# A two-layer graph network on one core: VectorE writes the second layer's bias into PSUM, the edge records and zeros leave in parts, and one more iteration stands ahead of the columns

## The chip, the cores and the metric

The kernel runs on one core of one Trainium2 chip. The metric is device time in microseconds (us), the median of several executions. Profiles are of one execution each, so a sum made from a profile is made against that execution's own time.

## What is computed

The reference adds to `x` (100000 nodes, 256 features, f32) the output of two graph layers and normalises each row:

```
def sage(x, src, dst, Wl, bl, Wr):
    agg  = segment_sum(x[src], dst);  cnt = segment_sum(1, dst)
    out  = (agg / max(cnt, 1)) @ Wl.T + bl + x @ Wr.T
    return out / max(norm(out), 1e-12)
h = sage(relu(sage(x, ..W1..)), ..W2..);  result = layernorm(x + h)
```

There are 125000 edges, sorted by `dst`: every node has a loop to itself, and 25000 edges are real ones. A node with nothing but its loop has mean equal to itself, so its layer is `x @ (Wl + Wr).T + b`, a plain dense product. Only nodes that receive a real edge need gathers.

## The kernel before

**Dense sweep.** Line 465 and its neighbours (`loops`) run 65 iterations of six steps (`k` = 0 to 5), each over two groups of 128 rows. For one step TensorE (PE) does the first layer into `ps_z1a` or `ps_z1b` (one bf16 matmul of `ones3` with `bias3` that starts the bank, L684, then eight f32 matmuls in the profile's count, L687), the second layer of the step before into `ps_z2a` or `ps_z2b` in the same form, and four transposes of the hidden rows into `ps_hT` (L723). ScalarE (ACT) takes squares, square roots, the ReLU and the copy of `ps_hT` to `hT`. VectorE (DVE) makes the inverse norms (L192, L195), adds `x` to the scaled second layer (L1047), takes the layer norm's statistics (L1052, L1056) and applies them (L1064, L1067). SyncE (SP) issues loads and stores of 512 KB in one queue. Each engine works in program order and waits on semaphores. The two `ps_z2` banks alternate: `layer_2` of step `u` may write the bank that `residual` of step `u - 1` has read, which it knows by `y_made`.

**What is added to the sweep.** The iterations come in an order written by hand:

- 5 iterations (`EARLY`) in which DVE also does one piece of edge work per step (`prepare`): it builds `record`, six numbers for each of 977 edges per partition, ready at `n == 22`, and the number of blocks `nb` at `n == 27`.
- Then `np` iterations, here 10, in which DVE picks out eight listed edges per partition at a time (`passes`, L1114 and L1118).
- One iteration (`between`): at `k == 0` DVE makes the indices of the first block (`keys(0)`), and GpSimd (POOL) gathers the records at those indices from DRAM; at `k == 4` DVE waits for them and makes the indices of `x` rows, which POOL then gathers.
- Then 28 iterations that each carry one block of eight columns of 128 edge rows: DVE sums (L212 to L233), ACT takes means, PE transposes them (`ps_colT`) and multiplies (`ps_col`), ACT stores. The first starts right behind `between`; the last column's end overlaps one more iteration.
- The rest of the 65 iterations are plain ones, "free" below. Ahead of the last one nothing but POOL's look-ups of `redirect` goes on beside them.

The first-column iteration needs gathers at its first step:

```
SUM = {0: (0, 1), 1: (2,), 2: (3,), 3: (4, 5), 4: (6,), 5: (7,)}
TURN = {1: 0, 3: 2, 4: 4, 6: 6}
MULTIPLY = {2: 0, 4: 2, 5: 4, 7: 6}
```

These tables say in which step a block's columns are summed on DVE, transposed and multiplied on PE (7 is step 1 of the next iteration).

**Records and zeros.** `record` goes to DRAM as one transfer in SP's queue behind the fifth iteration's transfers (L546). POOL fills unused rows of `h_all` with zeros: four rounds of eight transfers, with one wait behind each round (L619). POOL gathers nothing until both are done.

**Start.** ACT issues the loads of the first layer's two weights, the two biases and the second layer's weights. DVE adds the first layer's weights, then splits the bias in three bf16 parts (L892 to L894), and ACT copies these with six small transfers into `bias3` (L752), for which PE waits.

**Second layer of the columns.** After the sweep another block of the program, the last fifth of the time, works the columns' second layer. The change doesn't touch it.

Of the kernel before, what the change touches and what calls it, by code (L numbers as in the profile page):

```python
# [12 lines left out]
P = 128  # L13
# [22 lines left out]
EARLY = 5  # L36
SPREAD = 26
# [95 lines left out]
def edge_buffers(nc, stack, v):  # L133

    def sb(name, shape, dt=F32):
# [12 lines left out]
        "ramp": sb("ramp", [RP, N // RP], I32), "f_num": sb("f_num", [P, 1], I32),  # L148
# [191 lines left out]
def dense_and_first(nc, stack, v, b):  # L340
# [10 lines left out]
    def pb(name):  # L351
# [20 lines left out]
        sem, ("hT_made", "hT_copied", "z2_made", "z2_squared", "z2_normed"))  # L372
    z1_rooted, z1_step, z2_rooted, z2_step = map(sem, ("z1_rooted", "z1_step", "z2_rooted", "z2_step"))
# [12 lines left out]
    diag, onesf, ramp, f_num = (edges[n] for n in ("diag", "onesf", "ramp", "f_num"))  # L386
# [33 lines left out]
    def counts(eng):  # L420
        eng.wait_ge(nb_known, 1)
        nb = eng.value_load(v["nb_i"][0:1, 0:1], min_val=1, max_val=MAXB)
        n1 = eng.value_load(v["nb_i"][0:1, 5:6], min_val=0, max_val=TRI - 6 - EARLY) + 1
# [3 lines left out]
    def loops(eng, step, finale=None, prepare=None, passes=None, between=None, block_end=None, alone=None):  # L427

        for i in range(EARLY):
            for k in range(PAIRS):  # L430
                step(i, k, early=i == 0)
                if prepare:
                    prepare(PAIRS * i + k)
        nb, n1, np = counts(eng)
        with eng.Fori(0, np) as i:
            for k in range(PAIRS):
                step(i + EARLY, k)
# [53 lines left out]
    with nc.Block() as block:  # L491
        @block.sync
        def _(sp):
# [54 lines left out]
            with sp.Fori(0, np + 1) as i:  # L548
                with_columns(i + EARLY, None, None)
            np = np + EARLY  # L550
# [27 lines left out]
        def _(pool):  # L578
# [23 lines left out]

            pool.wait_ge(f_ready, 1)
# [10 lines left out]
            with pool.If(nb < end):  # L614
                with pool.Fori(0, end - nb) as i:
# [4 lines left out]
                    alone_wait(pool, filled, 16 * CB * i + 16 * CB, v["mark"])  # L620
            alone_wait(pool, record_out, 16, v["mark"])
# [46 lines left out]
        def _(pe):  # L668
# [5 lines left out]
            pe.wait_ge(bias_in, 16 * 6)  # L674
# [8 lines left out]
            def layer(z, aT, w, number, made):  # L683
                te.matmul(z[:], ones3[:], bias3[:, number], start=True, stop=False)  # L684
                for r in range(2):
                    for h in range(H):
                        last = te.matmul(z[:, r, :], aT[:, r, h, :], w[:, h, :], start=False, stop=(r == 1 and h == H - 1))  # L687
                last.then_inc(made, 1)

            def layer_2(i, k, par):  # L690
# [6 lines left out]
                layer(ps_z2[par], hT, W["w2s_sb"], 1, z2_made)  # L697

            def step(i, k, now=None, before=None, early=False, total=None):
# [805 lines left out]
```

## Time and profile before

| | us |
|---|---|
| Median of three runs | 2939.5 (2936.55 to 2941.17) |
| Profiled execution | 2936.1, of which the span of the trace is 2934.2 |
| Granted TensorE clock over the span | 0.987 of full speed |
| PE busy | 2778.1 (95%) |
| DVE busy | 2335.5 (80%) |
| ACT busy | 2172.3 (74%) |
| POOL busy | 1610.7 (55%) |
| Matmuls of L687 into `ps_z2a`, `ps_z2b` | 1568 and 1560, which is 391 steps of eight |

The rows below are read so: a time line begins with the start in us from the span's start and the length, then engine, source line, operation, output and input, and in brackets how long the engine stood idle just before and who released it. "x8" behind a line means that eight instructions are merged in it. "ACTq" and "POOLq" are the engines' issue of a transfer, which is not counted as busy. A row of a stretch gives the stretch and the busy us of PE, PE's weight loads, DVE, ACT and POOL, then clock, DMA share and GB/s.

### The profile page before, as it was taken

Reading aid. Unit: us, or ns where it says so; the run is one execution under the profiler, and the core shown is the slowest. Engines: PE = TensorE matmul, PEld = TensorE weight load, DVE = VectorE, ACT = ScalarE, POOL = GpSimd, SP = SyncE. Lnnn points to the kernel's source line nnn. Section 1 sums busy time; section 2 is a strip of 40 time slices with the busy share of each in tenths; the row PEclk is TensorE's granted clock in tenths of the full one; section 3 lists DMA queues with packets and bytes.
Section 4 is the critical chain, followed back from the end, with each engine's and each line's share of the span. In section 5 each row is a group of like instructions: output and inputs, shape, how many; then the busy total and the mean of one; then the engine's idle time right before and its main releaser. Section 6 shows DMA issues by size and latency. Waiting matters only on the chain. (4 is left out here: it accounts for less than half of the span.)

```text
span 2934.2 us, 66142 instructions
## 1 busy us (share of the span) xinstructions
PE 2778.1 (95%) x14458; PEld 2335.5 (80%) x14458; DVE 2335.5 (80%) x9171; ACT 2172.3 (74%) x8065; POOL 1610.7 (55%) x1687
## 2 busy tenths in 40 slices
PE   7989998999999999999999999999999699888887
PEld 6767776888888888888888888888888577777775
DVE  6979997777777777777777777777777699899997
ACT  5667775777777777777777777777777477777776
POOL 1020003777777777777777765545510277777776
PEclk9999999999999999999999999999999899999999
DMA  5676666677777777777777767767777456666664
GB/s 192 222 282 217 224 213 206 220 243 238 245 235 233 245 235 235 243 236 238 242 233 241 236 213 256 244 240 247 240 246 241 153 157 187 191 191 188 193 190 126
DMA packets 310481, 649.95 MB, mean 222 GB/s; under 512 B 64368, under 2 KB 180944, under 8 KB 310300
## 3 DMA queue, kind: packets, MB, share of 16 engines
q1 hardware_dynamic: 210480, 502.67, 49.7%
q0 software_dynamic: 66432, 116.14, 14.9%
q10 hardware_dynamic: 33516, 30.56, 3.0%
q8 instruction: 18, 0.29, 0.0%
q14 instruction: 35, 0.29, 0.0%
HBM read 354.97 MB, written 300.98 MB: 224 GB/s over the span
## 5 line engine op out<-in xcount | busy, mean ns | idle before, releaser
L626 POOL DMA_INDIRECT got<-edge_records,e_idx x232 | 232.6, 1003 | 333.2 <-DVE e_idx L994 263.2
L687 PE MATMUL ps_z1a<-w1s_sb,xT_tile 128*128 128x256 f32 x1568 | 373.9, 382 | 0.0
L687 PE MATMUL ps_z1b<-w1s_sb,xT_tile 128*128 128x256 f32 x1560 | 372.2, 382 | 0.0
L687 PE MATMUL ps_z2a<-w2s_sb,hT 128*128 128x256 f32 x1568 | 370.8, 379 | 0.0
L687 PE MATMUL ps_z2b<-w2s_sb,hT 128*128 128x256 f32 x1560 | 369.5, 380 | 0.0
L1259 POOL DMA_INDIRECT gathered<-h_all,get_idx x224 | 224.0, 1000 | 231.1 <-DVE get_idx L1432 162.4
L687 PEld LDWEIGHTS ps_z2a<-w2s_sb,hT 128*128 128x128 f32 x1568 | 299.1, 191 | 54.3 <-issue 0.3
L687 PEld LDWEIGHTS ps_z2b<-w2s_sb,hT 128*128 128x128 f32 x1560 | 297.8, 191 | 54.0 <-issue 0.3
L299 ACT ACTIVATE col_junk<-ps_col 128x256 bf16<-128x256 f32 x450 | 168.0, 379 | 221.2 <-PE ps_col L290 189.1
L687 PEld LDWEIGHTS ps_z1a<-w1s_sb,xT_tile 128*128 128x128 f32 x1568 | 300.5, 192 | 38.3
L687 PEld LDWEIGHTS ps_z1b<-w1s_sb,xT_tile 128*128 128x128 f32 x1560 | 299.3, 192 | 38.4 <-issue 0.3
L1052 DVE BATCH_NORM_STATS2 stats<-o_tile 128x6 f32<-128x256 f32 x782 | 294.4, 418 | 13.4
L1067 DVE TENSOR_SCALAR o_tile<-o_tile,mv,rstd 128x256 f32<-128x256 f32 x782 | 292.3, 416 | 14.4
L639 POOL DMA_INDIRECT gathered<-x,src_i x224 | 216.6, 967 | 125.8 <-PE ps_colT L272 61.5
L1265 POOL DMA_INDIRECT out<-col_out,put_idx x224 | 237.5, 1060 | 84.6 <-issue 63.3
L643 POOL DMA_INDIRECT redirect<-slot_i,put_i x224 | 231.1, 1032 | 68.3 <-issue 65.5
L270 PE MATMUL ps_colT<-ident,mean 128*128 128x128 f32 x900 | 179.5, 282 | 90.9 <-ACT mean L262 90.8
L660 POOL DMA_INDIRECT r_got<-redirect,r_idx x224 | 213.7, 954 | 85.1 <-issue 62.6
L641 POOL DMA_INDIRECT own<-x,dst_i x224 | 216.1, 965 | 69.5 <-issue 68.3
L723 PE MATMUL ps_hT<-ident,h_tile 128*128 128x128 f32 x1564 | 238.5, 275 | 9.7 <-ACT h_tile L817 8.4
L192 DVE RECIPROCAL q<-rt 128x2 f32<-128x2 f32 x782 | 125.5, 160 | 149.9 <-ACT rt L771 85.9
L808 ACT COPY hT<-ps_hT 128x512 f32<-128x512 f32 x391 | 223.8, 572 | 26.9 <-issue 13.9
(177 smaller groups left out, 7027.1 us busy)
## 6 DMA issues: line engine op xcount, KB each, us to landing
xT_tile<-xT SPq DMA_DIRECT2D x195, 512.0 KB, 5.1
x_tile<-x SPq DMA_DIRECT2D x195, 512.0 KB
h_all<-h_tile SPq DMA_DIRECT2D x195, 512.0 KB, 5.9
out<-o_tile SPq DMA_DIRECT2D x195, 512.0 KB
self_x<-own ACTq DMA_DIRECT2D x225, 128.0 KB
h_all<-col_out SPq DMA_DIRECT2D x225, 128.0 KB
own<-h_all SPq DMA_DIRECT2D x225, 128.0 KB
x_own<-self_x SPq DMA_DIRECT2D x225, 128.0 KB
```

The lines of the kernel that those rows point to most:

```text
L626: nc.gpsimd.indirect_dma_start(got[:, q, :], None, v["recs"], bass.IndirectOffsetOnAxis(v["e_idx"][:, q:q + 1], 0)).then_inc(rec_got, 16)
L639: nc.gpsimd.indirect_dma_start(b["gathered"][:, q, 0:D], None, x, bass.IndirectOffsetOnAxis(v["src_i"][:, q:q + 1], 0)).then_inc(s["gather ...
L641: nc.gpsimd.indirect_dma_start(b["own"][:, q, 0:D], None, x, bass.IndirectOffsetOnAxis(v["dst_i"][:, q:q + 1], 0)).then_inc(s["own"][q], 16)
L643: nc.gpsimd.indirect_dma_start(v["redirect"], bass.IndirectOffsetOnAxis(v["put_i"][:, q:q + 1], 0), v["slot_i"][:, q:q + 1], None, bounds_ ...
L660: nc.gpsimd.indirect_dma_start(r_got[:, q:q + 1], None, v["redirect"], bass.IndirectOffsetOnAxis(r_idx[:, q:q + 1], 0)).then_inc(r_found, 16)
L687: last = te.matmul(z[:, r, :], aT[:, r, h, :], w[:, h, :], start=False, stop=(r == 1 and h == H - 1))
L723: last = te.transpose(ps_hT[:, r, h * P:(h + 1) * P], ht[k // 2][:, 2 * (k % 2) + r, h * P:(h + 1) * P], ident[:])
L808: se.copy(hT[:].rearrange("p r h c -> p (r h c)"), ps_hT[:].rearrange("p r c -> p (r c)")).then_inc(hT_copied, 1)
L1052: last = ve.bn_stats(stats[:, r, :], ot[t][:, j + r, :])
L1067: last = ve.tensor_scalar(ot[t][:, j + r, :], ot[t][:, j + r, :], mv[:, par, r, 0:1], rstd[:, r:r + 1], ALU.subtract, ALU.mult)
L1259: nc.gpsimd.indirect_dma_start(b["gathered"][:, q, 0:D], None, table, bass.IndirectOffsetOnAxis(get_idx[j // HB][:, q % HB:q % HB + 1], 0) ...
L1265: nc.gpsimd.indirect_dma_start(out, bass.IndirectOffsetOnAxis(put_idx[j // HB][:, q % HB:q % HB + 1], 0), b["col_out"][:, q, :], None, bou ...
```

## The change

Five edits stand in it together.

1. **Seeding.** In `residual`, behind the statistics, DVE copies `bias2` (the second bias on all partitions, for two groups of rows) into the `ps_z2` bank that it has just read, and says so with `z2_free`. `layer_2` leaves out its bias matmul and adds onto what is in the bank. The first 15 iterations, and the first step of the iteration behind the passes, still use the matmul; there DVE only steps `z2_free`.
2. **One more iteration** without columns stands behind `between` and ahead of the first block. The total stays 65, so one plain iteration fewer follows the blocks.
3. **Records** leave on POOL's queue in eight parts (`PARTS`) of 122 or 123 edges each, with a wait behind each; SP's transfer is gone.
4. **Zeros** are waited for after every transfer.
5. **Start.** The bias loads come first, DVE splits the bias ahead of adding the first weights, two transfers replace six. `ramp`, a table of numbers that the start stores to DRAM, now lies in the memory of `record`, so DVE waits for that store before it writes `record`; a load of `bias2` is added.

```
+            act.dma_start(bias[0:1, 0:D], v["b1"].rearrange("(o d) -> o d", o=1)).then_inc(bias_read, 16)
+            act.dma_start(bias[0:1, D:2 * D], v["b2"].rearrange("(o d) -> o d", o=1)).then_inc(bias_read, 16)
             act.dma_start(W["w1l_sb"][:], v["w1l"].rearrange("(h k) n -> k h n", k=P)).then_inc(w1_read, 16)
...
-            for part in range(3):
-                for r in range(2):
-                    act.dma_start(bias3[part:part + 1, :, r, :],
-                                  bpart[0:1, part, :].rearrange("o (l n) -> o l n", l=2)).then_inc(bias_in, 16)
+            for r in range(2):
+                act.dma_start(bias3[0:3, :, r, :],
+                              bpart[0:1].rearrange("o t (l n) -> o t l n", l=2)).then_inc(bias_in, 16)
+            act.dma_start(bias2[:], bass.AP(v["b2"].tensor, 0, [[0, P], [0, 2], [1, D]])).then_inc(bias2_in, 16)
...
         for k in range(PAIRS):
-            step(np, k)
+            step(np, k, seeded=1)
             if between:
                 between(k)
+        np = np + 1
+        for k in range(PAIRS):
+            step(np, k)
...
-            sp.wait_ge(record_ready, 1)
-            sp.dma_start(recs.rearrange("(p e) r -> p (e r)", p=P), record[:].rearrange("p e r -> p (e r)")).then_inc(record_out, 16)
...
+            pool.wait_ge(record_ready, 1)
+            for part in range(PARTS):
+                at = slice(part * EPR // PARTS, (part + 1) * EPR // PARTS)
+                pool.dma_start(recs.rearrange("(p e) r -> p e r", p=P)[:, at, :], record[:, at, :]).then_inc(record_out, 16)
+                alone_wait(pool, record_out, 16 * part + 16, v["mark"])
+
             pool.wait_ge(f_ready, 1)
...
                         pool.dma_start(h_all[bass.ds(at, P), :], zeros[:]).then_inc(filled, 16)
-                    alone_wait(pool, filled, 16 * CB * i + 16 * CB, v["mark"])
-            alone_wait(pool, record_out, 16, v["mark"])
+                        alone_wait(pool, filled, 16 * CB * i + 16 * q + 16, v["mark"])
...
-            def layer(z, aT, w, number, made):
-                te.matmul(z[:], ones3[:], bias3[:, number], start=True, stop=False)
+            def layer(z, aT, w, number, made, seeded=False):
+                if not seeded:
+                    te.matmul(z[:], ones3[:], bias3[:, number], start=True, stop=False)
...
                 pe.wait_ge(hT_copied, u)
-                pe.wait_ge(y_made, u)
+                pe.wait_ge(z2_free, u)
...
                     last = ve.bn_stats(stats[:, r, :], ot[t][:, j + r, :])
                 last.then_inc(y_stats, 1)
+                if seeded:
+                    ve.tensor_copy(ps_z2[par][:], bias2[:]).then_inc(z2_free, 1)
+                else:
+                    dve.sem_inc(z2_free, 1)
                 alone_wait(dve, y_stats, u + 1, v["mark"])
```

PE's order in the loop of free iterations, a bit more than one step (names: z1 and z2 are the layers' banks, the instruction without a layer's name is the bias matmul). Before:

```order
459 L684 MATMUL ps_z1b<-bias,ones 128x512
460 L687 MATMUL ps_z1b<-w1s_sb,xT_tile 128x256 x4
461 L693 REGISTER_ALU
462 L684 MATMUL ps_z2b<-bias,ones 128x512
463 L687 MATMUL ps_z2b<-w2s_sb,hT 128x256 x4
464 L718 REGISTER_ALU
465 L723 MATMUL ps_hT<-ident,h_tile 128x128 x4
```

PE in the same place of the changed kernel:

```order
468 L695 MATMUL ps_z1b<-bias,ones 128x512
469 L698 MATMUL ps_z1b<-w1s_sb,xT_tile 128x256 x4
470 L705 REGISTER_ALU
471 L698 MATMUL ps_z2b<-w2s_sb,hT 128x256 x4
472 L730 REGISTER_ALU
473 L735 MATMUL ps_hT<-ident,h_tile 128x128 x4
```

The bias matmul ahead of the second layer is gone, the one ahead of the first layer stays.

DVE's order in the same loop, from the residual to the next step's norm. Before:

```order
857 L1047 SCALAR_TENSOR_TENSOR o_tile<-ps_z2a,rn,x_tile 128x256 x2
858 L1052 BN_STATS stats<-o_tile 128x6 x2
859 L1056 BN_AGGR mv<-stats 128x2 x2
860 L1064 RECIPROCAL rstd<-rt 128x2
861 L1067 TENSOR_SCALAR o_tile<-o_tile,mv,rstd 128x256 x2
```

DVE in the changed kernel:

```order
951 L1061 SCALAR_TENSOR_TENSOR o_tile<-ps_z2a,rn,x_tile 128x256 x2
952 L1066 BN_STATS stats<-o_tile 128x6 x2
953 L1069 COPY ps_z2a<-bias 128x512
954 L1074 BN_AGGR mv<-stats 128x2 x2
955 L1082 RECIPROCAL rstd<-rt 128x2
956 L1085 TENSOR_SCALAR o_tile<-o_tile,mv,rstd 128x256 x2
```

One copy of 128x512 stands between the statistics and their aggregation.

## Rows read from the trace of the kernel before

**Rows 1.** Busy time by stretch: column blocks, then free iterations.

```profile
1000.00:1200.00 200.00, 200.00 (x1076) 172.65 (x1074) 154.31 (x631) 155.79 (x582) 145.28 (x146) 1.00 0.73 239
2100.00:2200.00 100.00, 100.00 (x513) 85.84 (x512) 75.50 (x302) 78.83 (x325) 24.48 (x31) 1.00 0.71 243
```

**Rows 2.** PE in order of time, one step of a free iteration.

```profile
2052.36 0.60 PE L723 MATMUL ps_hT<-ident,h_tile 128*128 128x128 f32 x4
...
2054.74 0.38 PE L684 MATMUL ps_z2b<-bias,ones 128*128 128x512 bf16 x1
2054.95 1.89 PE L687 MATMUL ps_z2b<-w2s_sb,hT 128*128 128x256 f32 x8
2056.68 0.60 PE L723 MATMUL ps_hT<-ident,h_tile 128*128 128x128 f32 x4
```

**Rows 3.** DVE in order of time, one step of the same iteration.

```profile
2057.99 0.17 DVE L192 RECIPROCAL q<-rt 128x2 f32<-128x2 f32 x1 [0.59 <-ACT rt L771]
...
2060.20 0.25 DVE L1056 BATCH_NORM_AGGREGATE mv<-stats 128x2 f32<-128x6 f32 x2 [0.15 <-DVE stats L1052]
...
2062.31 0.17 DVE L192 RECIPROCAL q<-rt 128x2 f32<-128x2 f32 x1 [0.76 <-ACT rt L771]
```

**Rows 4.** Groups by form, DVE, 0 to 200 us: busy us, mean ns | idle.

```profile
L889 DVE TENSOR_TENSOR w1s_sb<-w1l_sb,w1r_sb 128x512 f32<-128x512 f32 x1 | 0.7, 691 | 3.9 <-DMA w1r_sb<-w1r 3.9
L906 DVE CAST src_f<-src_ints 128x978 f32<-128x978 int32 x1 | 0.7, 661 | 0.0
```

**Rows 5.** DVE, ACT and PE in order of time, steps 2 and 3 of a block.

```profile
1002.18 0.15 DVE L192 RECIPROCAL col_q<-col_rt 128x2 f32<-128x2 f32 x1
1002.64 0.84 ACT L792 ACTIVATE col_out<-ps_col,col_rn 128x256 f32<-128x256 f32 x2 [0.17 <-DVE col_rn L195]
1003.55 1.07 ACT L279 COPY colT<-ps_colT 128x512 f32<-128x512 f32 x2
1004.83 0.27 PE L288 MATMUL ps_col<-bias,ones 128*128 128x256 bf16 x1
1008.50 0.60 PE L723 MATMUL ps_hT<-ident,h_tile 128*128 128x128 f32 x4
1013.70 0.60 PE L723 MATMUL ps_hT<-ident,h_tile 128*128 128x128 f32 x4
```

**Rows 6.** DVE and PE in order of time, the first block's first steps.

```profile
500.23 0.49 DVE L212 SCALAR_TENSOR_TENSOR acc<-acc,cur,gathered 128x257 f32<-128x257 f32 x1 [7.52 <-DMA gathered<-x,src_i]
490.04 0.66 PE L723 MATMUL ps_hT<-ident,h_tile 128*128 128x128 f32 x4 [0.60 <-ACT h_tile L817]
502.30 0.69 PE L270 MATMUL ps_colT<-ident,mean 128*128 128x128 f32 x2 [7.57 <-ACT mean L262]
522.96 0.60 PE L723 MATMUL ps_hT<-ident,h_tile 128*128 128x128 f32 x4
```

**Rows 7.** Transfers (KB, us to landing), then PE, DVE and POOL in order of time.

```profile
edge_records<-record SPq DMA_DIRECT2D x1, 2931.0 KB, 12.7
h_all<-zeros POOLq DMA_DIRECT2D x32, 128.0 KB, 5.3
...
195.65 0.61 PE L684 MATMUL ps_z1a<-bias,ones 128*128 128x512 bf16 x1 [9.07 <-DMA xT_tile<-xT]
129.14 1.92 DVE L948 TENSOR_TENSOR pos<-record 128x977 f32<-128x977 f32 x1
467.89 1.02 POOL L626 DMA_INDIRECT got<-edge_records,e_idx  x1 [255.29 <-DVE e_idx L994]
```

**Rows 8.** DVE, ACT's issues and PE in order of time, the start.

```profile
6.72 0.41 DVE L892 CAST bpart<-bias 1x512 bf16<-1x512 f32 x1
9.55 3.69 ACTq L752 DMA_DIRECT2D bias<-bpart  x6
17.67 0.58 PE L684 MATMUL ps_z1a<-bias,ones 128*128 128x512 bf16 x1 [17.67 <-DMA bias<-bpart]
```

More of the change, by code:

```diff
@@ L385, in dense_and_first @@
     f_has, f_tmp, l_has, l_dst = (edges[n] for n in ("f_has", "f_tmp", "l_has", "l_dst"))
[L386 removed]
+    diag, onesf, f_num = (edges[n] for n in ("diag", "onesf", "f_num"))
+    ramp = record[0:RP].rearrange("p e r -> p (e r)")[:, 0:N // RP].bitcast(I32)
     bias, bpart, zeros = (edges[n] for n in ("bias", "bpart", "zeros"))
@@ L430, in loops @@
             for k in range(PAIRS):
-                step(i, k, early=i == 0)
+                step(i, k, early=i == 0, seeded=0)
                 if prepare:
@@ L436, in loops @@
             for k in range(PAIRS):
-                step(i + EARLY, k)
+                step(i + EARLY, k, seeded=0)
                 if passes:
@@ L681, in layer_1, with layer_2, step @@
                 layer(ps_z1[k % 2], xTt[t][:, j:j + 2], W["w1s_sb"], 0, z1_made)
-            def layer(z, aT, w, number, made):
-                te.matmul(z[:], ones3[:], bias3[:, number], start=True, stop=False)
+            def layer(z, aT, w, number, made, seeded=False):
+                if not seeded:
+                    te.matmul(z[:], ones3[:], bias3[:, number], start=True, stop=False)
                 for r in range(2):
                     for h in range(H):
-                        last = te.matmul(z[:, r, :], aT[:, r, h, :], w[:, h, :], start=False, stop=(r == 1 and h == H - 1))
+                        last = te.matmul(z[:, r, :], aT[:, r, h, :], w[:, h, :], start=False, stop=(r == 1 and h == H - 1),
+                                         skip_group_check=seeded)
                 last.then_inc(made, 1)
-            def layer_2(i, k, par):
+            def layer_2(i, k, par, seeded=True):
                 u = PAIRS * i + k
                 pe.wait_ge(hT_copied, u)
-                pe.wait_ge(y_made, u)
+                pe.wait_ge(z2_free, u)
                 if isinstance(u, int) and u == 1:
                     pe.wait_ge(w2_ready, 1)
-                layer(ps_z2[par], hT, W["w2s_sb"], 1, z2_made)
-            def step(i, k, now=None, before=None, early=False, total=None):
+                layer(ps_z2[par], hT, W["w2s_sb"], 1, z2_made, seeded)
+            def step(i, k, now=None, before=None, early=False, total=None, seeded=2):
                 u = PAIRS * i + k
@@ L704, in step @@
                     layer_1(i + 1, 0)
-                delayed(pe, i, k, 1, early, lambda: layer_2(i, k, (k + 1) % 2))
+                delayed(pe, i, k, 1, early, lambda: layer_2(i, k, (k + 1) % 2, bool(seeded) and not (seeded == 1 and k == 0)))
                 for block, j in beside(MULTIPLY, k, now, before):
@@ L808, in copy_hT, with step @@
                 se.copy(hT[:].rearrange("p r h c -> p (r h c)"), ps_hT[:].rearrange("p r c -> p (r c)")).then_inc(hT_copied, 1)
-            def step(i, k, now=None, before=None, early=False, total=None):
+            def step(i, k, now=None, before=None, early=False, total=None, seeded=2):
                 u = PAIRS * i + k
@@ L870, in _ @@
         def _(dve):
-            for one in (z2_step, z2_normed, y_made, y_stats, y_aggr):
+            for one in (z2_step, z2_normed, z2_free, y_made, y_stats, y_aggr):
                 dve.sem_inc(one, 2)
@@ L1074, in norm_1, with step @@
                 inverse_norm(nc, dve, rt1, q1, rn1, z1_step, u + 1, z1_normed)
-            def step(i, k, now=None, before=None, early=False, total=None):
+            def step(i, k, now=None, before=None, early=False, total=None, seeded=2):
                 u = PAIRS * i + k
```

27 lines of the change are left out of this document (15 added, 12 removed).

## The prediction

> **What bounds the kernel now.** I read the busy time by stretch first. In the column blocks and in the free iterations PE is busy in every one of the 200 and 100 us, DVE for 77% and 75%, at a granted clock of 1.00 [rows 1]. The waits say the same: no wait of PE in those stretches is worth a row. So from the first block to the last free iteration a shorter PE step shortens the kernel, as long as DVE, ACT and POOL still fit in it. Then I read where PE stands still outside of these stretches, and three places matter: the start, where it waits for the bias until 17.67 [rows 8]; 9.07 us for a load of `xT` at 186 to 196 [rows 7]; and the first block, whose gathers land late [rows 6]. The edits aim at one each, so the sum has four terms.
>
> **Seeding, PE's side.** In a free step the bias matmul starts at 2054.74 and the products at 2054.95, so it holds PE for 0.21 us (its listed 0.38 overlaps the next); from `ps_hT` to `ps_hT` a step is 4.32 [rows 2]. The second layer is worked 391 times (3128 matmuls in eights, in the table ahead). The 15 early and pass iterations hold 89 of them, and one more is unseeded: 301 lose their bias matmul, at 0.2133 each (the distance by the pattern of rows 2, 0.21 to 0.22) 64 us. The wait for `hT` stood ahead of the bias matmul and now stands ahead of the products, so its distance from the end of the last second layer stays as it is.
>
> **Seeding, DVE's side.** The copy of 128x512 f32 into PSUM is not in the trace. Upper end: the two-input add of 128x512 took 0.69. Lower end: a one-source op on 978 elements took 0.66, by length about 0.36 for 512 [rows 4]. I take 0.6, nearer the add, because the add has the very shape. The copy fills the 0.15 that DVE waits for its own statistics, so the net is about 0.45, at most 0.54.
>
> The Trainium skill, "VectorE: DVE Perf Modes", section "Why PSUM operands drop a tier", says that an f32 operand in PSUM allows one element a cycle and not the double rate. That would rule out the 0.36, which the double-rate cast of rows 4 suggests; by the page the free iterations come out alike and a block some 0.1 us longer. The trace has no DVE write of this kind into PSUM.
>
> Free step: DVE goes from one norm at 2057.99 to the next at 2062.31 with 0.76 of waiting for ACT [rows 3], so it works 3.56 of the 4.32. With 0.45 more that is 4.01, with 0.54 it is 4.10. PE's new step is 4.32 - 0.21 = 4.11. It fits, with next to nothing left. The step before had only 0.59 of waiting, and would be over by up to 0.2; DVE catches up in the next. I give back 3 us for all free iterations.
>
> Block: DVE has more room on the whole (23% of a 7.35 us step is 1.7), but not everywhere. At step 2 it has come from the long step 0 without a rest, and ACT waits 0.17 for its `col_rn`; ACT's first copy of `colT`, half of the pair that starts at 1003.55, is done near 1004.1, and PE needs it at 1004.83 [rows 5]. So 0.7 us are left there. PE comes up to 3 x 0.21 earlier, since three second layers stand between that point and the last place where PE led, and DVE one or two copies later, part of which its earlier idle takes. That leaves a PE wait of 0 to 0.5; I take 0.1 to 0.2 in each of 28 blocks, 4 us. Seeding: 64 - 3 - 4 = 57 us.
>
> **One more iteration.** DVE's first sum waited 7.52 for the gather and started at 500.23. PE's transposes waited 7.57 behind it, and from the `ps_hT` at 490.04 to that at 522.96 two steps took 32.9 us [rows 6]. What they should take: step 1 of the first block is a free step and two columns' transposes, like step 3 of a later block, 1013.70 - 1008.50 = 5.20; step 2 is a free step and the products, 4.32 + (1008.50 - 1004.83) = 7.99 [rows 2, 5]. So 13.2 would do, and 19.7 is lost. With six steps between, about 25 us, the first sum comes near 514 of the old time, and all gathers of the first columns have landed (the first at 500, and POOL's next ones come every 4 us against a column or two per 5 to 8 us step). The whole 19.7 goes. What is late next: nothing that I see; POOL's look-ups behind the blocks end near 2150 and the sweep near 2300, so the 26 us by which they move are free. The iteration itself costs nothing, since the total stays 65.
>
> **Records and zeros.** The record transfer is 2931 KB in one piece and took 12.7 us; the `xT` load behind it in SP's queue came late and PE waited 9.07. The bias matmul after it took 0.61 instead of 0.38, so PE restarted at the lower clock [rows 2, 7], and the pass behind it is drawn out: I count 1.5 for it. In eight parts of 366 KB, in another queue and from 131 us on, when PE's loads are in the air anyway, no part can hold a load for more than about an eighth of 12.7. I take 10.5 off. POOL must be through before the first record gather: it stood idle 255.29 us ahead of 467.89, and now gets the records as well, from 131 (the end of L948) on [rows 7]. Bounds for its work: 40 transfers, each at least 1 us; at most 12.7 for a part and 5.3 + 0.6 for a zero, 102 + 189 = 291 us. There are 337 less some 15 us that the earlier gains take. It is in time even at the upper end.
>
> A page speaks against cutting: the Trainium skill, "DMA: Bandwidth & Descriptors", section "Anatomy of one DMA", gives each transfer issued by GpSimd a fixed 2.0 us beside its bytes. By it the 36 added waits would cost POOL some 70 us, and 40 transfers about 120 with their issue. It changes no term here, because the rows above leave more than that; were POOL on the path, it would be the rival below.
>
> **Start.** The bias split began at 6.72 only because DVE waited for the weights ahead of it; six issues then took 3.69 from 9.55, and PE started 4.4 after the last [rows 8]. With two issues (1.2 us) the end of issue moves up 2.5, and the split can start as soon as two 1 KB loads have landed, 0 to 3 us earlier. 2.5 to 5.5: I take 4.5.
>
> **Sum.** 57 + 19.7 + 10.5 + 4.5 = 92 us. From the profiled execution, 2936.1, that is 2844. The median of the runs shown is 3.4 above that execution, so the forecast is 2847 against 2939.5.
>
> **The rivals.**
> DVE becomes the bound (0.14). If the copy costs 1.0 instead of 0.6, a free step of DVE is 4.41 against PE's 4.11, which gives the seeding back in the free iterations and more (some 125 steps at 0.3, 38 us), and a block loses another 0.5, 14 us. For: 4.01 against 4.11 is thin. Against: no DVE op of this length in the trace took over 0.69. Seeding is then worth about 5: 2847 + 52 = 2899. At 0.8 it is 4.21, 12 us back: 2859.
> The transfers keep PE waiting (0.12). Parts and zeros are still 7 MB beside the sweep, and the stall at 186 comes back in small pieces or the first block still starts late: 10 to 15 us of the terms are lost, 2860. For: zeros in rounds of eight were about when the stall came. Against: they ran before and after it without one.
> POOL is late (0.03), the one that ends slower. POOL works in order: records, zeros, then the first record gather, for which DVE stands at step 4 of `between` and, behind DVE, all engines. There is room for 320 / 40 = 8.0 us per transfer. Over that each further us costs 40. At 10.4 us the whole gain of 92 is gone, at 11 the time is 2967. Against: 5.3 in a round of eight.
> More than I gave (0.12): no stall in blocks, the start at its best, and the loads around the restart come smoother: another 8 to 10 us, 2838.
> The forecast holds the remaining 0.59.
>
> **Numbers.** 8 in 10 from 2833 to 2882: it reaches past the 2859 and the 2860 and leaves out 2899, POOL's case and a tail below. No change that a measurement can tell is within 0.2%, some 6 us; faster than that 0.95, the same 0.015, slower 0.035.
>
> **What would show it.** PE's step in a free iteration 4.11 and its busy time full; DVE's copy near 0.6, no idle of DVE ahead of the aggregation; the first block's `ps_colT` with no wait and step 1 and 2 at 5.0 and 7.8; no PE wait for `xT` near 190; POOL idle for 50 to 250 us ahead of its first record gather; PE's first matmul near 13. A copy over 0.7, or a PE that waits for `z2_free` or for `hT`, would make the prediction wrong, and so would a first record gather without idle ahead of it.

## The result, and the profile after

Timed beside the kernel before on the same chip, the changed kernel takes 2852.96 us (2851.92 to 2854.08, 4 runs) against 2940.34 (2936.55 to 2942.59, 4 runs): a ratio of 0.9704, 95% interval 0.9687 to 0.9721. It is 87 us faster. The forecast was 2847, so the time lies 6 us above it and inside the range.

The profiled execution took 2853.7 with a span of 2851.9, 82.3 less than the span before. The page's busy line and the two stretches that answer to [rows 1]:

```profile
PE 2704.7 (95%) x13987; PEld 2294.4 (80%) x14157; DVE 2474.1 (87%) x9474; ACT 2175.2 (76%) x8065; POOL 1611.1 (56%) x1695
...
1000.00:1200.00 200.00, 198.92 (x1055) 172.94 (x1068) 170.45 (x665) 160.45 (x598) 147.15 (x148) 1.00 0.75 245
2100.00:2200.00 100.00, 99.53 (x503) 87.63 (x511) 91.10 (x341) 82.79 (x340) 23.86 (x29) 1.00 0.75 254
```

PE is still the busy engine (in the free stretch no wait of it is listed; the trace lacks 154 records of the first layer's bias matmul, so PE's sums here are a little low), but DVE went from 77% to 85% in the blocks and from 75% to 91% in the free iterations. One free step, PE and DVE in order of time [rows 2, 3]:

```profile
2100.96 0.60 PE L735 MATMUL ps_hT<-ident,h_tile 128*128 128x128 f32 x4
2103.34 1.89 PE L698 MATMUL ps_z2b<-w2s_sb,hT 128*128 128x256 f32 x8
2105.07 0.60 PE L735 MATMUL ps_hT<-ident,h_tile 128*128 128x128 f32 x4
...
2102.27 0.17 DVE L193 RECIPROCAL q<-rt 128x2 f32<-128x2 f32 x1 [0.17 <-ACT rt L783]
2104.27 0.68 DVE L1069 COPY ps_z2a<-bias 128x512 f32<-128x512 f32 x1
2104.86 0.24 DVE L1074 BATCH_NORM_AGGREGATE mv<-stats 128x2 f32<-128x6 f32 x2
```

No bias matmul stands ahead of the second layer's products, and a step takes 4.11. DVE's copy starts its successor 0.59 later, the aggregation after it has no idle, and of the 0.76 that DVE waited for ACT's root 0.17 is left.

Part of a block, PE in order of time [rows 5]:

```profile
1033.12 0.60 PE L735 MATMUL ps_hT<-ident,h_tile 128*128 128x128 f32 x4
1035.50 1.89 PE L698 MATMUL ps_z2b<-w2s_sb,hT 128*128 128x256 f32 x8
1037.51 0.28 PE L289 MATMUL ps_col<-bias,ones 128*128 128x256 bf16 x1
1041.19 0.60 PE L735 MATMUL ps_hT<-ident,h_tile 128*128 128x128 f32 x4
```

Eight products hold PE for 1.73 (from 2103.34 to 2105.07 above), so after the second layer's it could have gone on at 1037.23; it goes on at 1037.51. This step takes 8.07 where the one without the wait takes 7.78. A block, from one `ps_hT` to the same one of the next block, is 43.22 instead of 44.13 (six bias matmuls of 0.2133 would make 42.85).

The start, the restart of PE at the passes' loop, the load of `xT`, the transfers (KB, median us to landing over the first 600 us) and POOL's first record gather [rows 7, 8]:

```profile
14.60 0.58 PE L695 MATMUL ps_z1a<-bias,ones 128*128 128x512 bf16 x1 [14.60 <-DMA bias<-bpart]
159.54 3.62 PE L698 MATMUL ps_z1b<-w1s_sb,xT_tile 128*128 128x256 f32 x8 [4.46 <-DVEq L1071]
184.01 1.89 PE L698 MATMUL ps_z1a<-w1s_sb,xT_tile 128*128 128x256 f32 x8 [0.44 <-DMA xT_tile<-xT]
...
h_all<-zeros POOLq DMA_DIRECT2D x32, 128.0 KB, 3.7
edge_records<-record POOLq DMA_DIRECT2D x7, 366.0 KB, 5.8
...
456.76 1.01 POOL L636 DMA_INDIRECT got<-edge_records,e_idx  x1 [130.65 <-DVE e_idx L1008]
```

PE starts at 14.60 instead of 17.67, the wait of 9.07 near 190 is 0.44, and POOL is ready 130.65 ahead of its first record gather.

**Where the 82.3 us came from.** The two programs do the same sweep steps in another order, so I counted PE's `ps_hT` transposes and set the same step of both beside each other. Us between the marks, in the profiled executions:

| from, to | before | after | difference |
|---|---|---|---|
| start of the trace to the first `ps_hT` | 25.39 | 21.97 | -3.4 |
| 89 steps on (the passes' last) | 432.36 | 424.33 | -8.0 |
| to step 3 of the third block (after: six steps more, 24.66 taken off) | 158.78 | 143.04 | -15.7 |
| to the last product of the sweep (after: six steps fewer, 24.66 added) | 1679.6 | 1628.6 | -51.0 |
| second layer of the columns | 638.1 | 634.0 | -4.1 |

The third line holds 21 seeded steps, but seeding brought nothing there: the kernel without it (experiment 1) takes 141.2 by the same count (167.13, less six steps of 4.32), and the kernel with seeding but without the added iteration takes 159.1, as long as the kernel before. So the third line is the added iteration's, and seeding's gain lies in the fourth.

### The profile page after: what moved, and what is told of

It reads as the page before. It is cut to its first block and busy times, and to the rows that moved or that the text cites. A ratio compares the mean times of both kernels' runs of the same rounds, so it can differ in the third digit from the quotient of the medians.

```text
span 2851.9 us, 65820 instructions
## 1 busy us (share of the span) xinstructions
PE 2704.7 (95%) x13987; PEld 2294.4 (80%) x14157; DVE 2474.1 (87%) x9474; ACT 2175.2 (76%) x8065; POOL 1611.1 (56%) x1695
## 5 line engine op out<-in xcount | busy, mean ns | idle before, releaser
L636 POOL DMA_INDIRECT got<-edge_records,e_idx x232 | 222.0, 957 | 208.8 <-DVE e_idx L1008 138.7
L649 POOL DMA_INDIRECT gathered<-x,src_i x224 | 223.2, 996 | 110.0 <-PE ps_colT L273 53.3
L1283 POOL DMA_INDIRECT out<-col_out,put_idx x224 | 231.7, 1034 | 85.5 <-issue 65.8
L651 POOL DMA_INDIRECT own<-x,dst_i x224 | 223.6, 998 | 69.5 <-issue 68.9
L280 ACT COPY colT<-ps_colT 128x512 f32<-128x512 f32 x450 | 239.1, 587 | 0.0
```

Source lines behind the costliest of these rows:

```text
L280: se.copy(b["colT"][buf][:], b["ps_colT"][buf][:]).then_inc(s["copied"], 1)
L636: nc.gpsimd.indirect_dma_start(got[:, q, :], None, v["recs"], bass.IndirectOffsetOnAxis(v["e_idx"][:, q:q + 1], 0)).then_inc(rec_got, 16)
L649: nc.gpsimd.indirect_dma_start(b["gathered"][:, q, 0:D], None, x, bass.IndirectOffsetOnAxis(v["src_i"][:, q:q + 1], 0)).then_inc(s["gather ...
L651: nc.gpsimd.indirect_dma_start(b["own"][:, q, 0:D], None, x, bass.IndirectOffsetOnAxis(v["dst_i"][:, q:q + 1], 0)).then_inc(s["own"][q], 16)
L1283: nc.gpsimd.indirect_dma_start(out, bass.IndirectOffsetOnAxis(put_idx[j // HB][:, q % HB:q % HB + 1], 0), b["col_out"][:, q, :], None, bou ...
```

## The experiments

All were timed in three rounds beside the kernel before, whose median was 2938.0 to 2941.1 in these batches. "First `ps_hT`" and "tail" (the second layer of the columns) are read from each profile.

**1. Each part undone by itself.** No seeding, so the bias matmul stands in every step:

```
-                if seeded:
-                    ve.tensor_copy(ps_z2[par][:], bias2[:]).then_inc(z2_free, 1)
-                else:
-                    dve.sem_inc(z2_free, 1)
+                dve.sem_inc(z2_free, 1)
```

> The changed kernel with the bias matmul back in every second-layer step and no copy on VectorE; all other edits stay. Theory (PE sets the pace behind the passes, 301 steps of 0.2133 us, less what DVE's load costs): 53 to 57 us slower than the changed kernel, so about 2908; a free step of PE back at 4.32 and a block at 44.1. If the first block's remaining waits come from the added copies on DVE, they vanish here and the loss is only about 48. Rival (part of the gain of seeding sits in the start of the first block): the loss is over 60.

Measured: 2904.65 (2901.9 to 2906.13), ratio 0.9884 (0.9867 to 0.9900), 51.7 above the changed kernel. The sweep ends 53.4 later, and 2.2 of that stood there at the first `ps_hT` (24.14) already, whose instructions the edit leaves alone. Seeding is worth 51, under the 53 to 57 expected and the 57 of the prediction.

Without the added iteration:

```
             if between:
                 between(k)
-        np = np + 1
-        for k in range(PAIRS):
-            step(np, k)
```

> The changed kernel without the added iteration; seeding, parts and start stay. Theory: the first block starts at once behind the iteration that makes its indices, DVE's first sum waits 7 to 8 us for the gather, PE's transposes as long, and PE restarts at the lower clock. The traces put the net worth of the iteration at 12 us, not the 19.7 predicted, so 2865. Rival (the 19.7 was right, and the 7.6 lost at the first block belong to other edits that stay here too): 2872.

Measured: 2878.54 (2876.52 to 2880.86), ratio 0.9797 (0.9781 to 0.9814), 25.6 above. Both numbers missed. The first block waits as before; PE in order of time:

```profile
496.67 0.69 PE L271 MATMUL ps_colT<-ident,mean 128*128 128x128 f32 x2 [9.09 <-ACT mean L263]
507.65 3.75 PE L695 MATMUL ps_z2b<-w2s_sb,hT 128*128 128x256 f32 x8 [4.40 <-DVE ps_z2b L1066]
```

The two waits cost 15.96 - 4.98 and 16.67 - 7.78 in their steps, 19.9 together, which is the 19.7 of the prediction over again. At the end of the sweep this kernel is 20.3 late; 2.9 of that it had at its first `ps_hT` (24.89), with the very instructions of the changed kernel ahead of it, so the iteration moves the sweep by 17.4. The traces without seeding agree: 158.8 in the kernel before and 141.2 in the one without seeding, 17.6. The other 5.1 are in the tail, which the edit doesn't touch (experiment 3).

The record again in one transfer on SP's queue, the zeros as changed:

```
+            sp.wait_ge(record_ready, 1)
+            sp.dma_start(recs.rearrange("(p e) r -> p (e r)", p=P), ...).then_inc(record_out, 16)
```

> The changed kernel with the records again as one transfer of 2931 KB in SP's queue behind the fifth iteration; zeros still one by one. Theory: PE waits again 7 to 9 us for xT near 185 and restarts at the lower clock, 8 to 10 us slower, 2861 to 2863. Rival (the zeros in rounds of eight were needed for the stall too): it is 3 us or less slower.

Measured: 2861.39 (2859.86 to 2864.90), ratio 0.9738 (0.9721 to 0.9754), 8.4 above, as expected, though its profile was 2.1 late at the first `ps_hT` already. PE's wait is back, and the matmuls behind it run at the lower clock (eight in 3.62 instead of 1.89):

```profile
192.15 3.62 PE L695 MATMUL ps_z1a<-w1s_sb,xT_tile 128*128 128x256 f32 x8 [6.90 <-DMA xT_tile<-xT]
```

The zeros again in rounds of eight, the records in parts:

```
-                        alone_wait(pool, filled, 16 * CB * i + 16 * q + 16, v["mark"])
+                    alone_wait(pool, filled, 16 * CB * i + 16 * CB, v["mark"])
```

> The zeros of the record table go out in rounds of eight as before instead of one at a time; the records stay in parts on GpSimd's queue. My theory: what cost PE 9.07 us of waiting for xT in the kernel before was the one large transfer on SP's queue, as records_sp showed (+8.4 us), and the zeros' rounds cost at most 1 us on PE, 2853 to 2854, with POOL through its zeros some 50 to 90 us sooner (before 326). Rival: rounds of eight delay the xT loads that run beside them, 1 wait of 2 to 4 us, 2855 to 2857.

Measured: 2853.46 (2852.70 to 2855.78), ratio 0.9704 (0.9688 to 0.9720), 0.5 above: no difference. With the record in parts, cutting the zeros' rounds did nothing. Whether rounds of eight made PE's wait longer while the record went in one transfer (9.07 in the kernel before, 6.90 with the zeros one by one) no run shows.

The start in its old order (bias split behind the weights' addition, six transfers instead of two):

> The start's order as in the kernel before: the split of the bias ahead of the addition of the first weights, and six transfers of bias parts; the rest as changed. My theory (the start's 4.5 us, of which the profile of the change showed 3.4): PE's first h transposes 3 to 4.5 us later than with the new start, all of it kept to the end, so 2856 to 2857.5. Rival: the start varies by 3 us between executions by itself (22.0 to 24.9 seen), and the gap between the old and new order is below 1 us, 2853 to 2854.

Measured: 2856.39 (2853.53 to 2856.56), ratio 0.9711 (0.9695 to 0.9728), 3.4 above, with the first `ps_hT` at 25.42 instead of 21.97. That is the theory's number, but it is not clear of what else moves the start: the four runs spread by 3, and in the kernels whose start is as changed the first `ps_hT` comes at 21.97 to 24.89. By the latest of these the new order is worth 0.5, by the changed kernel 3.4. The five undone parts add up to 51.7 + 25.6 + 8.4 + 0.5 + 3.4 = 89.6, the whole is 87.4: nearly independent, with up to 5 in a part from starts and tails that its edit doesn't touch.

**2. A second added iteration.** If the gathers of the first block were still late, or collided with the sweep's transfers, six more steps would help.

> The changed kernel with a second added iteration without columns. Theory: in the changed kernel the added iteration runs at a full iteration's rate of loads and stores just when GpSimd gathers for the first block, and the DMA engines are at 0.94 to 0.99 of their time from 485 to 515 us; ACT's two stores of self_x then hold ACT for 2.88 us in their issue, PE waits 1.96 for hT and restarts at the lower clock. With two iterations the gathers are over before the first block starts: no hold of ACT, no wait for hT there, 3 to 5 us faster, 2848 to 2850; the 1.26 us wait for xT near 498 stays. Rival (the hold belongs to the first block's own load, wherever it stands): the same hold 25 us later and no gain.

Measured: 2860.17 (2858.42 to 2861.64), ratio 0.9737 (0.9721 to 0.9753), 7.2 slower than with one. The sweep ends 0.7 sooner; the loss is in the tail, 639.2 instead of 634.0. The first block's second step takes 10.06 with two added iterations too (7.78 is its length in a later block). The DMA engines are 73% to 76% busy around it, not 94% to 98%, and PE waits 0.94 there for DVE's copy, so full DMA engines aren't what makes most of it.

**3. The changed kernel once more.** Nothing edited.

> The changed kernel once more, nothing edited, to separate what belongs to a kernel from what belongs to one execution. In the first profile of it the PE's first h transposes started at 21.97, the sweep's last layer-2 matmul at 2217.5, and 634.0 us of second-layer columns followed; the kernels with single parts undone had starts from 22.36 to 24.89 and tails from 632.8 to 639.2 (by the execution's gathers: VectorE waited 6.4 to 10.3 us for `gathered` in 2400 to 2700). If start and tail belong to the execution, this profile shows another start (22 to 25) or another tail (633 to 640) under the same instructions, and the runs spread by 5 us or more. If they belong to the kernel (where its code and loops fall), both repeat within 1 us and the median is again 2853 within 2 us.

Measured: 2853.54 (2852.52 to 2855.03), ratio 0.9706 (0.9689 to 0.9722). First `ps_hT` at 22.30, tail 634.6: both as in the first profile, within 0.6. So start and tail belong, as far as two profiles of one kernel can say, to the program and not to the execution, though the start moves between programs that begin with the same instructions. Over the profiles the tail goes with one wait, DVE's for a gather, in 2400 to 2700; of the changed kernel and of the one with two added iterations (us in total, times, longest):

```profile
DVE acc L213 <- DMA gathered<-h_all,get_idx: 6.4, 18, 0.6
```

```profile
DVE acc L213 <- DMA gathered<-h_all,get_idx: 10.3, 28, 0.5
```

The kernels with 4.8 to 7.4 us there have tails of 631.9 to 636.0, those with 9.4 to 10.7 (before, without and with two added iterations, and the loaded one below) 638.1 to 641.8. What in a program sets this I couldn't find: the instructions of the tail are the same in all. It stays open, and it is why medians that differ by 5 us are read here by their sweeps.

This profile also settled the first block. The first execution looked as if ACT was to blame: it stood 2.88 us in the issue of two stores while the DMA engines were 94% to 98% busy, and PE then waited 1.96 for its `hT`. In the second execution, the issue took 1.50, and the step was late all the same. PE, then DVE, then ACT, in order of time:

```profile
510.93 0.60 PE L735 MATMUL ps_hT<-ident,h_tile 128*128 128x128 f32 x4
514.84 1.96 PE L698 MATMUL ps_z2b<-w2s_sb,hT 128*128 128x256 f32 x8 [1.36 <-DVE ps_z2b L1069]
517.72 0.28 PE L289 MATMUL ps_col<-bias,ones 128*128 128x256 bf16 x1 [0.92 <-ACT colT L280]
...
506.98 0.48 DVE L213 SCALAR_TENSOR_TENSOR acc<-acc,cur,gathered 128x257 f32<-128x257 f32 x1
509.75 0.16 DVE L1015 COPY coming<-got 128x8 f32<-128x8 f32 x1
512.01 0.16 DVE L193 RECIPROCAL q<-rt 128x2 f32<-128x2 f32 x1
514.01 0.68 DVE L1069 COPY ps_z2b<-bias 128x512 f32<-128x512 f32 x1
514.60 0.24 DVE L1074 BATCH_NORM_AGGREGATE mv<-stats 128x2 f32<-128x6 f32 x2
...
516.17 0.84 ACT L829 ACTIVATE h_tile<-ps_z1a,rn 128x256 f32<-128x256 f32 x2 [2.17 <-DVE rn L196]
```

From 506.98 to 512.01 DVE sums two columns and unpacks the next records almost without a pause, 5.0 us on top of its 4.0 of a free step. In a later block this falls beside steps of 5 and 8.7 us, since PE multiplies the previous block's last columns there; in the first block no such columns exist, PE's two steps are 4.1 and 5.2, and PE comes to `ps_z2b` before DVE has freed it. Its next wait, for `colT`, goes back to DVE too: ACT copies `colT` behind its `h`, which waited 2.17 for DVE's norm. The step takes 10.48 here and from 10.19 to 10.48 in the other kernels that seed as the changed one and have one added iteration (7.78 in later blocks). It follows DVE's work: 9.86 without DVE's copy (7.99 in later blocks), 11.03 with a second instruction of 0.59 behind it (experiment 4). In the first profile it was 11.70, with a wait longer by 0.6 and the lower clock behind it (that stretch, the clock the third number from the end):

```profile
515.00:520.00 5.00, 4.55 (x14) 3.55 (x15) 4.74 (x15) 4.23 (x16) 3.78 (x5) 0.66 0.51 159
```

**4. How near DVE is to the bound.** A second DVE instruction of the copy's shape behind each copy, into a tile that nothing reads:

```
                     ve.tensor_copy(ps_z2[par][:], bias2[:]).then_inc(z2_free, 1)
+                    ve.tensor_tensor(load2[:, par], bias2[:], bias2[:], ALU.add)
```

> The changed kernel with a second VectorE instruction of 128x512 behind every bias copy (into a scratch tile that nothing reads; the result stays), so about 0.6 us more of VectorE per seeded step. It asks how near VectorE is to the bound, my rival of 0.14. In a plain step VectorE needs about 4.0 of 4.11 now: with 0.6 more it must set the pace, 4.43 (by a model of the two engines' order) to 4.6 (3.97 and 0.6), 133 such steps, 43 to 65 us more. In a block (VectorE 85% busy, 36.9 of 43.3 us) 8 x 0.6 = 4.8 still fit on the average, but not in each step: 43.3 to 44.2, up to 25 us over 28 blocks. Together 2896 to 2943. Were VectorE's spare time larger than I say (the copies cheap because something else sets the step), the total would rise by less than 30 us.

Measured: 2951.28 (2950.16 to 2952.38), ratio 1.0037 (1.0023 to 1.0051), 98 us above the changed kernel and 8 beyond the top of what I had expected. DVE, one round of it in a free iteration:

```profile
2057.87 0.68 DVE L1070 COPY ps_z2a<-bias 128x512 f32<-128x512 f32 x1
2058.46 0.68 DVE L1071 TENSOR_TENSOR load<-bias 128x512 bf16<-128x512 f32 x1
2059.05 0.24 DVE L1076 BATCH_NORM_AGGREGATE mv<-stats 128x2 f32<-128x6 f32 x2
```

The added work is 0.59 a step, and a free step grows from 4.11 to 4.57 (36.58 for eight): in 2100 to 2200 DVE waits 1.7 us in all, so DVE sets this pace, and it needs 4.57 - 0.59 = 3.98 of its own in the changed kernel. The spare time is 0.13 us a step; 114 free steps cost 51. A block grows from 43.2 to 44.4 in the mean, 34 us for 28 blocks (44.2 was the most expected), and the tail is 7.8 longer.

**5. The other bank too.** ScalarE has room (83% busy), so it can seed the first layer's bank. First in every step of the iterations behind the blocks:

```
                 last.then_inc(h_made, 1)
+                if first % 2:
+                    act.wait_ge(h_made, u + 1)
+                    se.copy(ps_z1[k % 2][:], bias1[:]).then_inc(z1_free, 1)
```

> One more part than the change: in the plain iterations behind the columns' blocks ScalarE copies the first layer's bias into ps_z1 right behind its h, and TensorE leaves out layer 1's bias matmul there (19 iterations or so, about 150 steps). TensorE then loses 0.2133 of its 4.11 us per step, 3.90 left, and VectorE's own work of about 4.0 us per step is the longer. Theory: VectorE sets about 3.95 to 4.0 per step, so 0.11 to 0.16 us a step, 16 to 25 us in all: 2828 to 2837. Rival 1: ScalarE's added copy of 0.57 us ahead of its squares lengthens the ring from h to hT to z2, and the step stays at 4.1 or grows: 2850 to 2865. Rival 2: with both engines full their waits add, 4.05 per step, 2843 to 2847.

Measured: 2851.92 (2850.92 to 2853.14), ratio 0.9698 (0.9682 to 0.9714). The total is rival 1's, but by another cause: ACT's wait for the load of `bias1` put the first `ps_hT` at 28.6, 6.6 late, and the sweep only made that up. The steps went as rival 2 has them: of six free steps five take about 3.99 and one 4.29, 24.22 to 24.35 in most iterations instead of 24.63, 4.04 to 4.06 a step, and all free steps together gave 7.0. ACT is full (columns as in the table of stretches above, ACT the fourth pair):

```profile
2100.00:2200.00 100.00, 99.18 (x495) 83.40 (x495) 92.64 (x348) 95.25 (x369) 24.30 (x31) 1.00 0.74 258
```

Then in every second step, with the load of `bias1` out of the way and the second layer's weights issued behind the bias parts:

```
+                step(i, k, first=1 if k % 2 else 2)
```

> ScalarE copies the first layer's bias into ps_z1 only in every second step (odd k), and only in the iterations behind the columns' blocks (some 120 steps); the loads of the second layer's weights are issued behind the bias parts' transfers. act_seed, with a copy in every step, had ScalarE busy 95.25 of 100 us in 2100 to 2200 and two steps in 8.3 us instead of 8.22: ScalarE had become the bound (3.55 and 0.59 more). Theory: with every second copy ScalarE needs 3.85 a step, TensorE 4.00, VectorE 4.01: 4.00 to 4.03 a step, 10 to 13 us less. At the start the bias parts, issued at 7.23, landed at 14.60 behind 512 KB of second weights on the same queue: without them ahead PE starts at 10 to 12, 2.5 to 4.5 us sooner. Together 2836 to 2841. Rival: the step stays at 4.11, as VectorE's waits for ScalarE grow by what TensorE saves; only the start gains, 2848 to 2851.

Measured: 2840.07 (2838.65 to 2841.51), ratio 0.9659 (0.9643 to 0.9675), 12.9 better than the changed kernel, 10.3 of it in the free steps. Two free steps take 3.93 and 4.11 or 3.89 and 4.11, 4.00 on the average, as said. (The 8.3 us for two steps of the kernel before this one, from which I had started, is the pair with the longest step; by its iterations two take 8.1.) The start gained only 0.4 (first `ps_hT` 21.61): the bias parts landed at 13.9, so the second weights ahead of them in the queue weren't what held them up.

The same in the blocks:

> As half_free, and the same in the 28 blocks of columns: every second step of a block loses layer 1's bias matmul, 4 x 0.2133 = 0.85 us of PE, and ScalarE gets 4 copies of 0.55, 2.2 us, where it was busy 160.45 of 200 us. Theory A (PE alone bounds the block, 42.85 of the 43.3 measured): 28 x 0.85 = 24 us on top of half_free, 2812 to 2817, a block of 42.45. Theory B (the block's steps end with ScalarE's chain of means, transposes and norms): the copy delays what the columns wait for, half the gain or less, a block of 42.9 to 43.3, 2826 to 2840. Theory C: slower than half_free, a block over 43.3.

Measured: 2850.10 (2847.76 to 2851.91), ratio 0.9694 (0.9678 to 0.9710): theory C. (I had counted four copies a block; with six steps it is three, 0.64 us of PE.) A block takes 43.49, although PE has 0.64 less to do. Two of the waits that took it back, PE in order of time:

```profile
1004.29 0.44 PE L271 MATMUL ps_colT<-ident,mean 128*128 128x128 f32 x2 [0.32 <-ACT mean L263]
...
1039.51 0.28 PE L289 MATMUL ps_col<-bias,ones 128*128 128x256 bf16 x1 [0.28 <-ACT colT L280]
```

ACT makes the columns' means and copies `colT` behind its `h`; the seed of 0.53 stands ahead of them and PE waits for what they make.

So ACT's copy belongs where ACT waits. It waits in the blocks, in 1000 to 1200 of the changed kernel, for the columns' products (us in total, times, longest):

```profile
ACT col_junk L300 <- PE ps_col L291: 28.0, 18, 2.2
```

```
                 delayed(act, i, k, 1, early, lambda: squares_2(i, k, (k + 1) % 2))
+                if first & 5 != 1:
+                    seed_1(u, k, first & 4)
                 for block, j in beside(MULTIPLY, k, now, before):
                     col["norms"](act, block, j)
```

> half_free (2840.1), and in the blocks of columns ScalarE's copy of the first layer's bias stands at the end of its step, ahead of the norms, in the four of six steps in which it waits there for TensorE's products anyway (28.0 us of waits for ps_col in 1000 to 1200 of the changed kernel, 6 a block). half_all had the copy right behind h in every second step: a block took 43.49 instead of 43.22 us although three bias matmuls of 0.2133 were gone (four, I wrote for it, but a block has six steps), because TensorE then waited 0.48 and 0.25 for the columns' means and 0.44 for colT. Theory (a copy at a place where ScalarE waits delays nothing): four bias matmuls less in a block, 43.22 - 0.85 = 42.37, 28 blocks, 24 us less, 2816; with a third of it lost to new waits 2824. Rival (in a block TensorE waits for ScalarE's chain wherever the copy stands): 43.1 to 43.5 a block, 2836 to 2848.

Measured: 2837.29 (2834.50 to 2837.88), ratio 0.9646 (0.9630 to 0.9662), the fastest of all: 15.7 below the changed kernel and 2.8 below the one with seeds only behind the blocks. ACT's wait for the products went to 17.7, and a block takes 42.91, 0.31 less of the 0.85 that left. The rest went into a wait for `colT`:

```profile
1034.19 0.28 PE L289 MATMUL ps_col<-bias,ones 128*128 128x256 bf16 x1 [0.57 <-ACT colT L280]
```

Between theory and rival: 0.31 in 28 blocks would be 8.7 us, and by 1710 the sweep is 6.0 ahead of the kernel before this one. Then, in the iteration in which the last block's columns end, PE waited three times for ACT's copy itself:

```profile
1721.64 1.96 PE L703 MATMUL ps_z1a<-w1s_sb,xT_tile 128*128 128x256 f32 x8 [1.47 <-ACT ps_z1a L826]
1731.09 1.99 PE L703 MATMUL ps_z1a<-w1s_sb,xT_tile 128*128 128x256 f32 x8 [1.21 <-ACT ps_z1a L826]
1736.46 1.99 PE L703 MATMUL ps_z1b<-w1s_sb,xT_tile 128*128 128x256 f32 x8 [1.21 <-ACT ps_z1b L826]
```

Most of its steps carry no products, so a copy at the step's end is late there. With ACT's copies behind `h` in that one iteration some 4 us more should go; that wasn't tried.

## Why the prediction came out as it did

**Seeding, 57 forecast, 51 measured.** The mechanism held: PE's step is shorter by the bias matmul, and DVE has room for the copy. PE's free step is the 4.11 said, the copy's 0.59 is the 0.6 taken (the bounds were 0.36 and 0.69), and DVE needs 3.98 a step by experiment 4, where 4.01 was worked out. The copy's 0.59 is near the two-input add and far from the 0.36 of the cast [rows 4]. By the Trainium skill, "VectorE: DVE Perf Modes", section "Why PSUM operands drop a tier", an f32 operand in PSUM allows no double rate, and the 0.59 of the trace agrees. The term was mis-sized in two places. In the blocks 0.1 to 0.2 of new waiting each, 4 us, was forecast, and it is 43.22 - 42.85 = 0.37, 10 us. The place was right (PE's wait for `colT` ahead of the products), and its bounds, 0 to 0.5, held it; I took too low a value. And the seeded steps ahead of the third block, counted at the full 0.2133, brought nothing, 21 of them or 4.5 us. There PE waited for the copy itself, which the prediction had named as a sign of being wrong: 0.64 at 454.31 and, in order of time,

```profile
477.50 1.96 PE L698 MATMUL ps_z2b<-w2s_sb,hT 128*128 128x256 f32 x8 [1.13 <-DVE ps_z2b L1069]
```

and 1.36 in the first block of the second execution. DVE's room was worked out for a free step and for a later block; here it has edge work beside short steps of PE. The free iterations, given 3 us of loss, lost nothing.

**One more iteration, 19.7 forecast, 17.4 measured** by the kernel without it (15.7 between the two first traces, where the first block's step 2 took 1.2 longer than in the second execution). The step that failed is in "the whole 19.7 goes" and "what is late next: nothing that I see". The two waits did go; PE's transposes in the first block's step 1 have none, and that step is 5.18 to 5.23 for the 5.0 said. Step 2 was to be 7.8 and is 10.5 (11.7 in the first profile), because DVE has two column sums and the unpacking of the records beside two short steps of PE. In the kernel before, the wait for the gathers stood in front of this; it was there to be seen, as 5 us of DVE work in a step that PE ends in 4 to 5. Another 1.2 went into a wait for `xT` (1.26 at 498.20; 0.82 in the second execution), and 2.7 into three steps in and behind `between`, against 0.8 before, the 1.13 above among them. Which transfers held up that load wasn't tried.

**Records and zeros, 10.5 forecast, 8.0 measured.** The wait of 9.07 went but for 0.44. The step that failed is the reckoning that a wait removed is a wait gained. DVE sets the pace of the passes: PE's steps take 4.7 to 4.9 there, not 4.32. While PE stood still in the kernel before, DVE ran ahead, and the seven steps behind the wait went at 4.32, where the changed kernel is at DVE's pace at once. At the step of the wait the gap grew by 11.3, and within seven steps 2.6 of it were gone. The kernel with the record on SP's queue shows the same, 8.4 and then 2.6 back. Another 1.5 went in the step that enters the passes' loop, 11.26 instead of 9.79, while the parts were under way; it is 10.21 in the second execution, and its cause was not tried. Between the first `ps_hT` and the passes' last step the record's one transfer brings back 5.2 of the 8.0; for the other 2.8 no run stands alone. The zeros, by their own run, are worth nothing beside a record in parts.

POOL kept to its bounds. Its parts ran from 127.60 to 165.18 and its zeros to 325.58, some 198 us of the 291 allowed, and 130.65 were left (50 to 250 forecast). By the Trainium skill, "DMA: Bandwidth & Descriptors", section "Anatomy of one DMA", the fixed cost of a transfer issued by GpSimd is about 2.0 us. Here it was more: the waits for 128 KB, issued one at a time while the DMA engines moved 236 to 283 GB/s in all, come to 113.9 for 28, 4.1 each, and the longest was 5.8.

**Start, 4.5 forecast, 3.4 measured** by the profiles and by the run with the old order, and not clear of the 2.9 by which an untouched start moves between kernels. PE's first matmul was to be near 13 and is at 14.60. The last bias part was issued by 8.86 instead of 13.24, 4.4 sooner, as said; but from there to PE's start it took 5.7 instead of 4.4.

**The tail, not forecast, 4.1.** The change doesn't touch it. It brought the total nearer to the forecast than the terms are.

Sum: 6 us less by seeding, 2 by the first block and 1 more by its longer step in the first profile, 2.5 by the records, 1 by the start, 4 given by the tail: 92 - 12.5 + 4 = 83, where the spans differ by 82.3. The total came so near the forecast partly by luck, as the tail gave back a third of what the four terms lacked. The rival in which DVE becomes the bound stayed out by 0.13 us a step. The rival in which transfers keep PE waiting, 10 to 15 us, came near in size, but mostly by another cause: what DVE has to do in the blocks and around the first of them.

## What to carry to other kernels

When a wait goes, ask which engine sets the pace there: if it is one that ran ahead during the wait, a quarter of the gain can go back within a few steps, and if a first pass of a loop has its work stacked otherwise than later passes, the stack is late next. A bias copied into PSUM by an idle engine takes a matmul off TensorE at its full price, until that engine has 0.1 us a step left; the copy belongs at the place where its engine waits for something anyway, and the same copy ahead of work that others wait for costs all it gives. Undo each part by itself, and read every run by the same step of the loop, since here an untouched stretch moved by 5 us.

## What the runs showed of the hardware

- A VectorE copy of 128x512 f32 from SBUF to PSUM is listed with 0.68 and lets the next instruction start 0.59 later; ScalarE's is listed with 0.59 and takes 0.53. The fastest kernel uses both.
- ScalarE stood 2.88 us in one execution, and 1.50 in another, in the issue of two stores of 128 KB while the DMA engines were 94% to 98% busy over the 5 us; in later blocks two mostly take 0.7.
- Behind waits of PE of 3.6 to 6.9 us the next eight matmuls took 2.70 to 3.75 instead of 1.89. Behind shorter waits it went either way: 3.17 behind 1.96 (granted clock 0.66 over those 5 us), 2.72 behind 1.92 (the record on SP's queue), but 1.96 behind 1.36 and 1.99 behind 2.43 (the fastest kernel).
- GpSimd's transfers of 128 KB, one at a time, were waited for 4.1 us each while the DMA engines moved 236 to 283 GB/s in all.
- A stretch of 635 us with unchanged instructions took from 631.9 to 641.8 in different programs, and 634.0 and 634.6 in two executions of one.
